# First hop of a graph network: the low one-hots of 98 counted tiles move from VectorE to GpSimd

### Which function is being tuned?

```python
def hop(h, _):
    msg = h[row] * norm[:, None]
    h_new = jax.ops.segment_sum(msg, col, num_segments=n)
    return (h_new, None)
h, _ = jax.lax.scan(hop, x, None, length=K_HOPS)
```

### Which lines change?

GpSimd makes `low` for the first 98 counted tiles once the last scatter of the edge stage is done, before it waits for the stored hop table. They are written into the last columns of `counts`, which no tile reaches until later, and not into the five rooms. TensorE waits for a semaphore of GpSimd as well before these products. VectorE makes the codes of all tiles as before, and `low` from tile 98 on.

```diff
@@ -28,6 +28,7 @@
 CODES = 5
 PAIRED = 83
 CODES_AHEAD = CODES - 2
+LOWS_APART = 98
 STRIPS = 6
 PLACES = 8
 STEP_COST, SCATTER_COST, TENSOR_TURN, SCALAR_TURN = 21, 100, 650, 650
@@ -394,7 +395,7 @@
         gate_product gate_seeded gate_ready core_seeded core_done msg_ready msg_upper msg_split0 msg_split1 hot_ready scattered agg_added
         slow_hot slow_scattered slow_added
         node_work node_rows node_scaled counts_cleared w_l_stored final_loaded
-        slow_begun part_free
+        slow_begun part_free low_ready
         codes_ready column_cleared built strip_ready evac_done column_added
         far_signed far_free far_ready far_spread far_hot far_gathered far_copied
         h_turned h_ready logits_done logit_rows logit_top expd y_added y_stats y_moments lse_ready
@@ -655,7 +656,16 @@
 
         def codes_of(a):
 
-            return codes[a % CODES], low_hot[a % CODES], NB * plan.unit(entry_of[a])[2]
+            return codes[a % CODES], NB * plan.unit(entry_of[a])[2]
+
+        assert LOWS_APART <= 2 * NB and plan.upper[max(plan.tile(a) for a in range(LOWS_APART)) + 4] + WIDEST < plan.span - 2 * P
+
+        def low_of(a):
+
+            if a >= LOWS_APART:
+                return low_hot[a % CODES][:, :]
+            at_column = plan.span - P * (1 + a // NB)
+            return counts[:, a % NB, at_column:at_column + P]
 
         def carry_of(e):
             u = e - SHARED
@@ -888,6 +898,12 @@
                 if g in beta_at:
                     add_beta(beta_at.index(g))
 
+            pool.wait_ge(S["scattered"], NG)
+            for a in range(LOWS_APART):
+                n = plan.tile(a)
+                nc.gpsimd.tensor_scalar(low_of(a), wide[:, 0:P], low_c[:, n:n + 1], None, ALU.is_equal).then_inc(
+                    S["low_ready"], 1)
+
             pool.wait_ge(S["hop_stored0"], 16 * all_copies)
             for g in range(DENSE, NG):
                 gather(hop_table[0], hop_rows, HOP_SLOTS, DENSE, "h0_gathered", (("h0_scattered", 1),), g)
@@ -1092,16 +1108,18 @@
                 of = plan.banks_of(e)
                 wait_count(pe, S["evac_done"], plan.last_in_banks(e) + 1)
                 for a in tile_entries[e]:
-                    code, low, columns = codes_of(a)
+                    code, columns = codes_of(a)
                     each = columns // len(of)
                     opens, closes = a == tile_entries[e][0], a == tile_entries[e][-1]
                     carried = opens and plan.carried(e)
                     pe.wait_ge(S["codes_ready"], a + 1)
+                    if a < LOWS_APART:
+                        pe.wait_ge(S["low_ready"], a + 1)
                     for n, bank in enumerate(of):
-                        last = nc.tensor.matmul(banks[:, bank, 0:each], low[:, :], code[:, each * n:each * (n + 1)],
+                        last = nc.tensor.matmul(banks[:, bank, 0:each], low_of(a), code[:, each * n:each * (n + 1)],
                                                 start=opens, stop=closes and (n > 0 or not carried), skip_group_check=True)
                     if carried:
-                        last = nc.tensor.matmul(banks[:, of[0], 0:NB], low_hot[(a - 1) % CODES][:, :], carry_of(e),
+                        last = nc.tensor.matmul(banks[:, of[0], 0:NB], low_of(a - 1), carry_of(e),
                                                 start=False, stop=closes, skip_group_check=True)
                     last.then_inc(S["built"], 1)
 
@@ -2128,9 +2146,10 @@
                 if e < SHARED and a == tile_entries[e][0]:
                     first_of[e] = dve.value_load(code_base_i[0:1, e:e + 1], min_val=0, max_val=plan.span)
                 n = plan.tile(a)
-                code, low, columns = codes_of(a)
+                code, columns = codes_of(a)
                 wait_count(dve, S["built"], a - CODES + 2)
-                nc.vector.tensor_scalar(low[:, :], wide[:, 0:P], low_c[:, n:n + 1], None, ALU.is_equal)
+                if a >= LOWS_APART:
+                    nc.vector.tensor_scalar(low_of(a), wide[:, 0:P], low_c[:, n:n + 1], None, ALU.is_equal)
                 u = e - SHARED
                 if a == tile_entries[e][0] and u >= 0 and u % CARRIES == 0:
                     many = min(CARRIES, NE - e)
@@ -2417,6 +2436,7 @@
                 for c in range(NC):
                     node_stage(c, 0, NODE_PIECES + (c == NC - 1) * 2 * OWN_ROWS)
                 dve.wait_ge(S["node_work"], NODE_END)
+                dve.wait_ge(S["low_ready"], LOWS_APART)
                 nc.vector.memset(counts, 0.0).then_inc(S["counts_cleared"], 1)
                 for c in range(NC):
                     lower_chunk(c)
```

### Where does the old version spend its time?

The page is one execution under the profiler, slowest core; times in us unless marked ns, Lnnn a source line. Parts: engine busy times, 40 slices in busy tenths (PEclk is TensorE's granted clock), DMA queues, the critical chain, the costliest instruction groups (busy, mean ns, idle before and its releaser), DMA issues. The chain is left out here.

```text
span 2551.2 us, 47659 instructions
## 1 busy us (share of the span) xinstructions
PE 2319.1 (91%) x15657; PEld 1798.3 (70%) x15657; DVE 1979.4 (78%) x4764; ACT 1637.1 (64%) x3134; POOL 1428.3 (56%) x1427
## 2 busy tenths in 40 slices
PE   8889999999999999999999965899999898988964
PEld 4489999999999999999989851455555444544433
DVE  5768888888989889899989998987777742435555
ACT  2178888888888898989888863655676620203124
POOL 0055666676555655565655422566666626666663
PEclk9999999999999999999999986999999999989976
DMA  6366666666556566566656522455466355555542
GB/s 231 127 197 190 189 202 193 184 177 179 170 175 179 170 176 186 169 185 178 187 173 179 171 82 91 118 136 146 128 159 164 96 171 195 182 200 188 174 133 90
DMA packets 276201, 422.35 MB, mean 166 GB/s; under 512 B 127666, under 2 KB 198596, under 8 KB 273908
## 3 DMA queue, kind: packets, MB, share of 16 engines
q0 software_dynamic: 90368, 281.11, 37.2%
q1 hardware_dynamic: 170076, 116.99, 15.4%
q10 hardware_dynamic: 15512, 21.17, 2.4%
HBM read 354.78 MB, written 64.37 MB: 164 GB/s over the span
## 5 line engine op out<-in xcount | busy, mean ns | idle before, releaser
L870 POOL DMA_INDIRECT gathered<-p_table,src_t x784 | 792.7, 1011 | 629.4 <-issue 289.0
L870 POOL DMA_INDIRECT gathered<-hop_table,src_t x576 | 594.4, 1032 | 434.0 <-issue 150.8
L1039 PE MATMUL banks<-w_hi,hidden_hi 128*128 128x256 f32 x1568 | 463.3, 295 | 14.4 <-ACT banks L1420 10.1
L1039 PE MATMUL banks<-w_lo,hidden_hi 128*128 128x256 f32 x1568 | 442.3, 282 | 0.0
L1039 PE MATMUL banks<-w_hi,hidden_lo 128*128 128x256 f32 x1568 | 441.7, 282 | 0.0
L1535 ACT CAST counts<-banks 128x686 f32 (+3 forms) x382 | 295.7, 774 | 177.7 <-PE banks L1104 76.9
L1413 ACT CAST msg_hi<-room 128x512 fp32r<-128x512 f32 x392 | 242.2, 618 | 150.8 <-DVE room L1915 138.6
L1915 DVE TENSOR_TENSOR room<-banks,gate 128x512 f32<-128x512 f32 x392 | 269.7, 688 | 68.4 <-issue 52.5
L1039 PEld LDWEIGHTS banks<-w_hi,hidden_hi 128*128 128x128 f32 x1568 | 297.5, 190 | 25.8 <-issue 15.0
L1101 PE MATMUL banks<-codes,low_hot 128*128 128x343 f16 (+3 forms) x958 | 239.9, 334 | 79.2 <-DVE codes L2140 50.3
L1903 DVE SCALAR_TENSOR_TENSOR hidden_lo<-banks,hidden_hi 128x512 fp32r<-128x512 f32 x392 | 266.8, 685 | 47.1 <-ACT hidden_hi L1406 34.7
(11 more groups left out here) (222 smaller groups left out, 5109.4 us busy)
## 6 DMA issues: line engine op xcount, KB each, us to landing
ea<-in_edge_attr SPq DMA_DIRECT2D x196, 128.0 KB
counts_saved<-counts SPq DMA_DIRECT2D x16, 1568.0 KB
ring<-counts_saved SPq DMA_DIRECT2D x16, 1568.0 KB
gathered<-p_table,src_t POOLq DMA_INDIRECT x784
p_table<-p_t ACTq DMA_DIRECT2D x48, 256.0 KB, 2.0
gathered<-hop_table,src_t POOLq DMA_INDIRECT x576
hop_table<-parts SPq DMA_DIRECT2D x10, 896.0 KB
x_saved<-x_room SPq DMA_DIRECT2D x7, 896.0 KB
```

Of the source, the lines that this page charges most:

```text
L870: pool.indirect_dma_start(out=rows[:, n % slots, j, :], out_offset=None, in_=table[:, :], in_offset=bass.IndirectOffsetOnAxis(ap=src_t[:, ...
L1039: last = nc.tensor.matmul(banks[:, 4 + half, j % 2 * H:(j % 2 + 1) * H], lhs, rhs, start=False, stop=n == len(products) - 1, skip_group_ch ...
```

### How long did it take before?

| What | Value |
|---|---|
| Median time | 2446.16 us |
| Span of the profiled execution | 2551.2 us |
| Busy share of the span: TensorE, VectorE, ScalarE, GpSimd | 91%, 78%, 64%, 56% |
| Last product of the edge stage's scatter ends | 1516.2 us |
| First low one-hot on VectorE starts | 1540.8 us |
| First gather of the first hop starts | 1559.7 us |
| 1540.8 to 1560 us: VectorE, TensorE, GpSimd busy; granted clock | 17.56, 13.83, 0.31 of 19.20 us; 0.64 |
| 1605 to 1620 us: VectorE, TensorE busy; granted clock | 15.00, 11.28 of 15.00 us; 1.00 |
| 1620 to 1650 us: VectorE, TensorE busy; granted clock | 30.00, 26.65 of 30.00 us; 1.00 |
| 1750 to 1900 us: VectorE, TensorE busy; granted clock | 112.69, 141.38 of 150.00 us; 1.00 |

### Faster or slower?

The edit hardly moved the run time (+0.43%).

The change made the kernel slower: 2455.91 us (median of 4 runs, 2454.64 to 2459.29) against 2445.64 us (2442.85 to 2449.34). The ratio is 1.0043, with a 95% interval of 1.0029 to 1.0057; 10.3 us were lost where 5.7 were to be gained.

The account below looks back on a forecast made before the run. VectorE was taken to bound the kernel where the change acts. 15.7 us saved, less 4 for TensorE and 7 for contention, was put at 5 to 6 us gained: predicted 2440.5 us, range 2430 to 2451.

Parts of the forecast that it names:

- VectorE sets the pace from the first code row on: From 1540.8 us on VectorE, making a low one-hot and a code row per counted tile, was said to set the pace.
- The 36.8 us for which TensorE stood idle: Ahead of the 441-column products, TensorE's 36.8 us of idle time was read as waiting for VectorE's codes.
- 98 low one-hots are worth 15.7 us of VectorE: On VectorE, each removed low one-hot was to save 0.16 us, so 98 save 15.7 us.
- some 11 us are lost again to TensorE and to contention: Off the saving: 4 us as TensorE is next to limit, 7 us for VectorE and GpSimd colliding in memory.
- the price of a GpSimd one-hot: On GpSimd, a 128x128 one-hot was to cost 0.35 us, so 98 take about 34 us.
- end near 1551 us, before the gathers may start: GpSimd's 98 one-hots were to end near 1551 us, ahead of the gathers' possible start at 1559.7 us.
- not 70: About 70 of GpSimd's one-hots were to lie ready when TensorE's products begin.
- TensorE never waited for one of them, as forecast: At the 441-column products, TensorE was never to wait for a one-hot made by GpSimd.
- The way to slower that was named: Each GpSimd one-hot holds VectorE up for its whole length, 34 us against 15.7 saved, ending near 2460 us; slower 0.16.

Follow-up runs that it names:

- the control: The changed kernel with none of the 98 one-hots moved, GpSimd waiting for the last scatter and then the stored hop table as before; 2448.91 us in one execution.

### Why was the prediction wrong?

A gather is issued by GpSimd and brings rows of the hop table; the first sparse scatter is TensorE's first product that needs them, and it needs `hot_half`, a one-hot that VectorE makes, as well.

The main cause: GpSimd needs 0.71 us for one 128x128 one-hot (69.6 us for 98), so it ends 70 us behind the last scatter of the edge stage, while the hop table is stored after 44 us. The gathers start 26 us late, and TensorE waits 18.0 us for the first of them. With 56 one-hots moved in place of 98 that wait was gone and the kernel took 2444.6 us against 2455.9; with 42 unused one-hots added to those 56 it took 2456.8 us; and with the 56 and the gathers merely held back by 17.6 us, 2451.1 us (at most 2.6 of these 6.5 us stood in its trace already ahead of the gathers).

Step by step:

- That VectorE sets the pace from the first code row on was right: without the change it was busy for 37.64 of the 39.5 us up to the first sparse scatter, and TensorE for 28.43. The evidence given for it was misread. The 36.8 us for which TensorE stood idle in front of its 441-column products were taken as its waits for the codes, but 25.15 of them are one wait that ends with the very first code row; what it waits for is the node work ahead of that row, which the change does not shorten. In the control 25.1 of 32.3 us are this one wait, and 7.2 us are left.
- That 98 low one-hots are worth 15.7 us of VectorE, of which some 11 us are lost again to TensorE and to contention, was about right, and the 11 us were on the cautious side. From the first code row to the first `hot_half` VectorE took 31.3 us in place of 38.6, so 7.3 us were gained there, and 3.6 us between the first sparse scatter and the last product of the count matrix; 3.1 us went the other way, as the node work of VectorE ends later beside a busy GpSimd. 7.3 + 3.6 - 3.1 = 7.8 us. The sum itself was 15.7 - 4 - 7 = 4.7 us; it was put down as 5 to 6, and the forecast used 5.7.
- The step that failed is the price of a GpSimd one-hot. It was put at 0.35 us, half of a 758 ns add of 256 columns. That scaled an instruction's time with its columns and its inputs. The shortest of the 98 took 0.59 us, half of them over 0.63 us, the first 2.5 us. From this follows the second wrong statement, that they "end near 1551 us, before the gathers may start": they needed 69.6 us in place of 34, and the 44 us between the last scatter and the stored table were not enough. When the products began some 38 lay ready, and not 70; even so TensorE never waited for one of them, as forecast, but for the gathers behind them.
- So the sum was short of one term. The first sparse scatter comes 0.9 us after `hot_half` in the control, and would have come 60.4 us behind the last scatter with 98 moved; it came at 76.9, which is 16.5 us of late gathers. 3.1 - 7.3 + 16.5 - 3.6 = 8.7 us, against 9.1 us between the ends of the two traces. TensorE's clock adds nothing to it: 4 us behind the first scatter it was back at full speed with the change, and 8 us behind it without.
- The way to slower that was named, each one-hot holding VectorE up for its whole length, is not what happened, and that its 2460 us lie near the measured 2455.9 is chance. With the change VectorE reached its first `hot_half` 4.2 us sooner than without (59.5 against 63.7 us). 56 one-hots that nobody used cost 4.4 us, not 56 x 0.6 = 34 us. Contention is real, though: with 98 made that nobody used, and VectorE making all its own, the first sparse scatter came 11.5 us late without TensorE waiting for a gather.
- The Trainium skill's SBUF — State Buffer, section "SBUF: two separate sides", says of the port pair that the two engines share that whichever starts first, a GpSimd instruction or a VectorE one in a two-port mode or with two inputs in SBUF (the latter against a GpSimd one that reads SBUF), has it for the whole instruction while the other is blocked. The traces show something milder here. Up to the first code row GpSimd had a one-hot of 0.59 us or more under way for 27.68 of 27.70 us, and VectorE's two-input instructions of 7 or 14 columns took 0.22 to 0.24 us in place of 0.17, where a block for a whole one-hot would have added up to 0.59 us to each. Beside 98 unused one-hots VectorE's pair of a low one-hot and a code row took 0.59 us in place of 0.41. The measurement decides.

The size that does fit, 56, gave 0.9993 of the time before (0.9983 to 1.0003): the first sparse scatter comes 2.4 us earlier, and that is all, as the 3.2 us by which the node work ends later eat more than half of the 5.6 us gained behind it. Whether another number, or a start of the one-hots that spares the node work, gives more was not tried.

### What carries over to other kernels?

Work given to an idle engine has to fit into the time before that engine's next duty on the critical path, and what counts is the engine's own price for one small instruction: take it from an instruction of the same kind, or else bound it by the whole of the nearest one, not by a fraction. Here 44 us hold an estimated 62 one-hots at 0.71 us, not 98. An engine that waits for a transfer looks idle, but whatever is put ahead of the wait delays everything behind it once it outlasts the transfer. A gain on the engine that sets the pace does not show when its consumer needs two things, and the other has become the later.

### What did the runs show of the hardware?

- A GpSimd tensor_scalar of 128x128 float16 elements took at least 0.59 us, with VectorE idle (13 of them, median 0.60 us) as well as busy; the means over a run, with the slow first one, were 0.68 to 0.75 us. An iota of the same shape took 0.24 us, so the write alone says nothing of the price.
- The first such instruction took 2.3 to 2.5 us in each of the runs.
- Small two-input instructions of VectorE suffered beside them: those of 7 or 14 columns went from 168 to 222 ns (those of one line, 8 of them) and from 170 to 243 ns (another, 7 of them), while normalization statistics of 256 columns stayed at 410 ns. Products of two 128x256 tiles on one line went from 479 to 520 ns, those of another line only to 487. VectorE's busy time in the node work behind the last scatter rose by such delays from 23.31 us without the one-hots to 26.43 beside them.
- Low one-hots and code rows in turn slowed from 0.41 to 0.59 us a pair; code rows alone, without low one-hots between them, came beside GpSimd's one-hots at four and a column add in 1.29 us.
